# Feed-forward matmuls as seven block products of summed operands in place of eight

## The diff under test

The tokens are taken in pairs of blocks (a, b), the inner dimension and the output features in halves. Seven products P1 to P7 of blocks or of sums of blocks make the four output blocks C11, C12, C21, C22. A bank collects one product and then, by accumulation, the next; between them ScalarE copies a bank into its neighbour (`seed`) or into SBUF (`s5`, `u2`), and VectorE adds these back (`add12`, `add22`).

In the up part a group g is 256 features by 1024 tokens: 28 matmuls for 32. The sums of token blocks are made by GpSimd during the attention (`row_sum`), four of 128x512 for each of eight block pairs; the sums of weights by VectorE (`sums1`). ScalarE takes half of the absolute sums of W2. Gelu outputs of the second 1024 tokens go to DRAM (`spill`) and come back while the down part runs (`h_in`).

In the down part the token pairs q = 0 and 1 are made by eight classical block products, tile by tile as the weights come; the pairs 2 to 7 by seven products of 16 matmuls. VectorE makes the sums of weights (`sums2`, 16 of each kind, 128x512) and of gelu outputs (`sums_h`).

```diff
+PRODUCTS = ("P1", "P5", "P4", "P6", "P2", "P3", "P7")
...
+    def down_bank(q, name):
+        v, w = (pSS, pST) if q % 2 else (pW, pY)
+        return {"C11": v[:, 0:512], "C12": v[:, 512:1024],
+                "C21": w[:, 0:512], "C22": w[:, 512:1024]}[name]
...
+        def spill(u):
+            for par in range(2):
+                e.wait_ge(aG, 2 * (2 * u + 1) + 1 + par)
+                e.dma_start(out=h_scr[2 * u + par].rearrange("p k x -> p (k x)"),
+                            in_=hst[:, par, :]).then_inc(dHS[par], 16)
...
         res_in(0)
         res_in(1)
         for n in range(32):
+            if n in (0, 4, 12, 16):
+                q = {0: 0, 4: 1, 12: 2, 16: 3}[n]
+                down_product(e, q, "C22" if q < 2 else "P4")
+                h_in(q + 4)
             final_out(n)
             if n + 2 < 32:
...
+        def row_sum(name, p, k):
+            a, b = 8 * p + k, 8 * p + 4 + k
+            if name == "T1":
+                if k == 0:
+                    for t in range(8 * p, 8 * p + 8):
+                        turned(e, t)
+                    unit_filled(e, ("qk", 3) if p == 0 else own_unit(15))
...
+        def sums1(u):
+            w = w1c[u % 3]
+            e.wait_ge(sT1, u + 1)
+            e.tensor_tensor(w[:, 4, :], w[:, 2, :], w[:, 3, :], ALU.add).then_inc(sWA, 1)
+            e.wait_ge(sWA, 2 * u + 1)
+            e.tensor_tensor(w[:, 5, :], w[:, 4, :], w[:, 0, :],
+                            ALU.subtract).then_inc(sWA, 1)
+            e.tensor_tensor(w[:, 2, :], w[:, 0, :], w[:, 2, :], ALU.subtract)
+            e.wait_ge(sWA, 2 * u + 2)
+            e.tensor_tensor(w[:, 6, :], w[:, 1, :], w[:, 5, :],
+                            ALU.subtract).then_inc(sWS, 1)
...
+        def add12(g):
+            product(e, g, "P3")
+            e.wait_ge(aU2, g + 1)
+            b = up_bank(g, "C12")
+            e.tensor_tensor(b, b, u2[:, g % 2, :], ALU.add).then_inc(dC12, 1)
+        def add22(g):
+            product(e, g, "P7")
+            e.wait_ge(aS5, g + 1)
+            m = set_before(g)
+            if m is not None:
+                e.wait_ge(aG, 2 * m + 2)
+            e.tensor_tensor(up_bank(g, "C22"), up_bank(g, "C21"), s5[:, g % 2, :],
+                            ALU.add).then_inc(dC22, 1)
...
+        first, second = slice(0, 1024), slice(1024, 2048)
+        for g in range(1, NG):
+            if g == 18:
+                e.wait_ge(pTH, 1)
+                threshold(up_bank(18, "C22")[:, 0:1], 1, C_T2)
+            add12(g)
+            add22(g)
+            if g == 17:
+                e.wait_ge(sA2[0], 8)
+                e.wait_ge(sA2[1], 8)
+                e.tensor_reduce(cc(C_S2), cc(C_A2, 16), AX, ALU.add).then_inc(sTR, 1)
+            if g % 2 and g <= 27:
+                ternary1((g + 3) // 2)
+            elif g <= 28:
+                sums1(g // 2 + 1)
+            if g % 2 == 0 and 2 <= g <= 16:
+                abs_sum2(g - 1)
+            if g in (18, 22, 26):
+                ternary2((g - 18) // 4, first)
+            if g in (20, 24, 28):
+                ternary2((g - 20) // 4, second)
+            if 28 <= g < 31:
+                ternary2(g - 25, first)
+            if 29 <= g:
+                ternary2(g - 26, second)
+        for u in range(6, NU):
             ternary2(u)
...
+                e.wait_ge(sTWA, u + 1)
+                e.tensor_tensor(t2, w[:, 3, :], t1, ALU.subtract).then_inc(sTW, 1)
+            elif name == "T3":
+                e.tensor_tensor(w[:, 1, :], w[:, 3, :], w[:, 1, :],
+                                ALU.subtract).then_inc(sTW, 1)
+            else:
+                e.tensor_tensor(t4, w[:, 2, :], t2, ALU.subtract).then_inc(sTW, 1)
...
+        for u in range(NU):
+            sums2(u, "T1")
+        for u in range(NU):
+            sums2(u, "T2")
+        for name in ("S1", "S2", "S3", "S4"):
+            sums_h(2, name)
...
+            if q >= 2 and name == "C22":
+                e.wait_ge(aD5, q - 1)
+                e.tensor_tensor(res[:, n % 2, :], res[:, n % 2, :], ds5[:],
+                                ALU.add).then_inc(dRU, 1)
+                e.wait_ge(dRU, 2 * (q - 2) + 1)
+            if q >= 2 and name == "C12":
+                e.wait_ge(aDU, q - 1)
+                e.tensor_tensor(res[:, n % 2, :], res[:, n % 2, :], du2[:],
+                                ALU.add).then_inc(dRU, 1)
+                e.wait_ge(dRU, 2 * (q - 2) + 2)
+            down_product(e, q, name if q < 2 else LAST_OF[name])
             if n >= 2:
                 dO.wait_done(e, n - 2)
+            src = "C21" if q >= 2 and name == "C22" else name
+            e.tensor_tensor(osb[:, n % 2, :], down_bank(q, src), res[:, n % 2, :],
                             ALU.add).then_inc(dOE, 1)
+        for n in range(8):
+            out_part(n)
+        for u in range(NU):
+            sums2(u, "T3")
+        for u in range(NU):
+            sums2(u, "T4")
+        for q in range(2, 8):
+            more = q + 1 < 8
+            if more:
+                sums_h(q + 1, "S1")
+                sums_h(q + 1, "S2")
+                sums_h(q + 1, "S3")
+            out_part(4 * q)
+            out_part(4 * q + 1)
+            out_part(4 * q + 2)
+            if more:
+                sums_h(q + 1, "S4")
+            out_part(4 * q + 3)
...
+        def seed(g):
+            product(e, g, "P1")
+            if g == 2:
+                unit_emptied(e, ("wo", 30))
+            elif g:
+                e.wait_ge(aG, 2 * set_before(g) + 2)
+            e.copy(up_bank(g, "C21"), up_bank(g, "C11")).then_inc(aSD, 1)
+        def keep5(g):
+            product(e, g, "P5")
+            if g >= 2:
+                e.wait_ge(dC22, g - 1)
+            e.copy(s5[:, g % 2, :], up_bank(g, "C12")).then_inc(aS5, 1)
+        def keep_u2(g):
+            product(e, g, "P6")
+            if g >= 2:
+                e.wait_ge(dC12, g - 1)
+            e.copy(u2[:, g % 2, :], up_bank(g, "C21")).then_inc(aU2, 1)
+        def gelu(g, par):
+            u, p = g // 2, g % 2
+            j = 2 * u + par
+            if par:
+                product(e, g, "P4")
+                e.wait_ge(dC22, g + 1)
+            else:
+                e.wait_ge(dC12, g + 1)
...
+            seed(g)
+            keep5(g)
+            if g >= 2:
+                gelu(g - 1, 1)
+            keep_u2(g)
+            if g % 2 and g <= 15:
+                abs_sum2(g - 1)
+            gelu(g, 0)
+            if g == 0:
+                gelu(0, 1)
+        gelu(NG - 1, 1)
+        for q in range(2, 8):
+            down_product(e, q, "P1")
+            evicted(e, q - 2, "C21")
+            e.copy(down_bank(q, "C21"), down_bank(q, "C11")).then_inc(aDS, 1)
+            down_product(e, q, "P5")
+            if q > 2:
+                evicted(e, q - 1, "C22")
+            else:
+                e.wait_ge(dC22, NG)
+            e.copy(ds5[:], down_bank(q, "C12")).then_inc(aD5, 1)
+            down_product(e, q, "P6")
+            if q > 2:
+                evicted(e, q - 1, "C12")
+            else:
+                e.wait_ge(dC22, NG)
+            e.copy(du2[:], down_bank(q, "C21")).then_inc(aDU, 1)
...
+        def up(g, name):
+            u, p = g // 2, g % 2
+            m = set_before(g)
+            if name == "P1":
+                e.wait_ge(sT1, u + 1)
                 if g == 0:
                     unit_emptied(e, ("s", 31))
                 elif g == 2:
+                    unit_emptied(e, ("wo", 31))
+                else:
+                    e.wait_ge(aG, 2 * m + 1)
+            elif name == "P5":
+                e.wait_ge(sWS, u + 1)
+                if g == 0:
+                    e.wait_ge(gX, ROW_NO[("T3", 0, 3)])
+                elif g == 1:
+                    e.wait_ge(gX, 32)
+            elif name == "P4":
+                e.wait_ge(dC22, g + 1)
+            elif name == "P6":
+                e.wait_ge(aSD, g + 1)
+            elif name == "P3":
+                e.wait_ge(aS5, g + 1)
+            elif name == "P7":
+                e.wait_ge(aU2, g + 1)
+            elif name == "P2" and g == 18:
+                e.wait_ge(aG, 2 * m + 2)
+                e.wait_ge(sTR, 2)
+                e.matmul(up_bank(g, "C22")[:, 0:1], consts[:, C_ONES:C_ONES + 128],
+                         cc(C_S2), start=True, stop=True).then_inc(pTH, 1)
...
+        for blk in range(4):
+            for q in range(2):
+                for u in range(4 * blk, 4 * blk + 4):
+                    e.wait_ge(sT2, u + 1)
+                    if u == 0:
+                        e.wait_ge(aG, 2 * NG - 2 + 2 * q)
...
+        def down(q, name):
+            if name == "P1":
+                evicted(e, q - 2, "C11")
+                if q >= 4:
+                    for jh in range(2):
+                        dHL.wait_done(e, 2 * (q - 4) + jh)
+            elif name == "P5":
+                evicted(e, q - 2, "C12")
+                e.wait_ge(sH["S1"], q - 1)
+            elif name == "P6":
```

(219 more changed lines are left out.)

199 lines of the change are left out of this document (124 added, 75 removed).

## What the kernel has to compute

```python
xn = _layernorm(x, axis=-1)
x = x + _L0_attn_ref(xn, Wq, Wk, Wv, Wo, g_weight) + _L0_ffn_ref(xn, W1, b1, W2, b2)

def _L0_ffn_ref(x, W1, b1, W2, b2):          # x [2048, 1024] on each core
    h = jnp.einsum('bsd,fd->bsf', x, _ternary(W1)) + b1       # W1 [4096, 1024]
    h = jax.nn.gelu(h, approximate=False)
    return jnp.einsum('bsf,df->bsd', h, _ternary(W2)) + b2    # W2 [1024, 4096]

def _ternary(w):                              # values -1, 0, 1
    scale = jnp.maximum(jnp.mean(jnp.abs(w)), 1e-08)
    return jnp.clip(jnp.round(w / scale), -1.0, 1.0)
```

## The kernel as it stood

| | |
|---|---|
| time, median of 3 runs | 754.02 us (751.76 to 755.41) |
| profiled execution, slowest core's span | 749.4 us (cores 745.1 to 749.4) |
| TensorE matmul busy | 685.2 us, 91% |
| VectorE, ScalarE, GpSimd busy | 428.7, 234.7, 100.1 us |
| mean granted TensorE clock | 0.991 of full speed on both dies |
| chain that ended last | TensorE 82%, VectorE 7%, issue 5%, ScalarE 4%, DMA 2% |

### One profiled run, no edit

The page is one execution under the profiler, slowest core; times in us unless marked ns, Lnnn a source line. Parts: engine busy times, 40 slices in busy tenths (PEclk is TensorE's granted clock), DMA queues, the critical chain, the costliest instruction groups (busy, mean ns, idle before and its releaser), DMA issues.

```text
span 749.4 us, 11528 instructions; the slowest of 8 cores (745.1 to 749.4 us)
## 1 busy us (share of the span) xinstructions
PE 685.2 (91%) x3995; PEld 336.9 (45%) x4050; DVE 428.7 (57%) x644; ACT 234.7 (31%) x319; POOL 100.1 (13%) x131
## 2 busy tenths in 40 slices
PE   2767888987889889999999999999999999999998
PEld 1334554544445444444444444444444444444443
DVE  7677675879766567286564543541753554401563
ACT  3456565648656543123333233332000000000000
POOL 3112222234231212010000001010110000000000
PEclk9999999999999999999999999999999999999999
DMA  7884574756869525768857315341363876301774
GB/s 156 195 158 101 110 122 96 172 159 196 238 176 266 142 71 163 224 211 271 274 175 248 140 62 202 131 155 70 115 221 116 230 211 189 99 0 35 227 221 136
DMA packets 65415, 121.49 MB, mean 162 GB/s; under 512 B 22096, under 2 KB 28112, under 8 KB 65360
## 3 DMA queue, kind: packets, MB, share of 16 engines
q1 hardware_dynamic: 46752, 64.46, 29.6%
q0 software_dynamic: 18608, 56.30, 27.2%
HBM read 103.30 MB, written 16.78 MB: 160 GB/s over the span
## 4 chain that ended last, share of the span: by engine, by line
PE 82%; DVE 7%; issue 5%; ACT 4%; DMA 2%; DVEq 0%; POOL 0%; SPq 0%; ACTq 0%; POOLq 0%
PE pST L1243 8%; PE pSS L1243 7%; PE pW L1243 7%; PE pY L1265 7%; PE pSS L1265 7%; PE pW L1265 7%; PE pST L1265 7%; PE pY L1243 7%; PE pSS L1016 4%; PE pW L1173 3%; PE pW L1016 3%; PE pSS L1173 3%; PE pSS L1005 2%; ACT Am L958 2%; DVE rst L715 1%
## 5 line engine op out<-in xcount | busy, mean ns | idle before, releaser
L1265 PE MATMUL pW<-w2t,hT 128*128 128x512 bf16 x251 | 65.4, 379 | 0.3
L1265 PE MATMUL pY<-w2t,hT 128*128 128x512 bf16 x250 | 65.2, 379 | 0.4
L1265 PE MATMUL pSS<-w2t,hT 128*128 128x512 bf16 x251 | 65.3, 379 | 0.3
L1265 PE MATMUL pST<-w2t,hT 128*128 128x512 bf16 x251 | 65.3, 379 | 0.3
L525 POOL TENSOR_SCALAR_AFFINE_SELECT Am<-Am 128x1024 bf16<-128x1024 bf16 x32 | 36.2, 1130 | 203.3 <-ACT Am L958 203.3
L1243 PE MATMUL pST<-xnT,w1t 128*128 128x512 bf16 x272 | 61.5, 379 | 0.0
L1243 PE MATMUL pSS<-xnT,w1t 128*128 128x512 bf16 x256 | 57.9, 379 | 0.4 <-DVE consts L734 0.4
L1243 PE MATMUL pW<-xnT,w1t 128*128 128x512 bf16 x256 | 57.9, 379 | 0.0
L1243 PE MATMUL pY<-xnT,w1t 128*128 128x512 bf16 x240 | 54.2, 379 | 0.0
L748 DVE TENSOR_SCALAR w1t<-stg,consts 128x2048 bf16<-128x2048 f32 (+1 forms) x18 | 21.0, 1164 | 53.3 <-PE pY L1243 53.0
L518 POOL DMA_DIRECT2D stg<-w1r x32 | 25.1, 785 | 158.1 <-DVE w1t L751 145.4
(11 more groups left out here) (185 smaller groups left out, 1042.0 us busy)
## 6 DMA issues: line engine op xcount, KB each, us to landing
stg<-w1r POOLq DMA_DIRECT2D x32, 1024.0 KB, 7.3
stg<-w2r SPq DMA_DIRECT2D x16, 1024.0 KB, 8.5
stg<-w2r POOLq DMA_DIRECT2D x16, 1024.0 KB, 6.4
xr<-x SPq DMA_DIRECT2D x16, 512.0 KB, 5.7
res_scr<-rst SPq DMA_DIRECT2D x16, 512.0 KB, 4.2
res<-res_scr SPq DMA_DIRECT2D x32, 256.0 KB, 3.8
xs<-x SPq DMA_DIRECT2D x32, 256.0 KB, 4.3
out<-osb SPq DMA_DIRECT2D x32, 256.0 KB, 3.2
```

The costliest lines, as they stand in the source:

```text
L1265: return e.matmul(out_bank(n), hT[:, j, 128 * t:128 * t + 128], w2t[8 * dh + j // 4][:, j % 4, :], start=(j == 0), stop=(j == NJ - 1))
```

## On the chip

New time over old: 1.0756, so slower.

The kernel takes 810.72 us after the change (median; 807.34 us the lowest), 754.71 us before beside it: a ratio of 1.0756, 95% interval 1.0707 to 1.0805, slower.

The account below looks back on a forecast made before the run. The prediction took TensorE to bound the kernel where the change acts, with VectorE and ScalarE queues it now waits for. Its terms, -48.3 + 8 + 44 + 2, sum to about 6 us: 757 us, range 738 to 774.

Parts of the forecast that it names:

- The matmuls removed: Feed-forward stage: up part 1,024 to 896 matmuls, down part 1,024 to 928, removing 48.3 us, all on the path.
- "Slower", 757 us: Whole kernel: -48.3 + 8 + 44 + 2, about 6 us more; 757 us, slower given a chance of 0.46.
- GpSimd's sums "perhaps 2 us": Attention stage: GpSimd's sums cost perhaps 2 us.
- The up part, 8 us: Up part: VectorE has about 10 us of work per 12 us of matmuls; 8 us of TensorE waits expected.
- this one was foreseen: Last blocks of the up part: some of the 8 us of waits, as the second layer's loads are late.
- Between the parts, 44 us: Up part's end through pair 2: late W2 tiles and VectorE's queue hold TensorE; loss 44 us.
- 58 predicted: Between the parts: the last W2 threshold pair is done about 58 us after the up part ends.
- (79): Pair 2, the first by seven products: its first product may start near 79 us, after VectorE's 19 us of sums.
- (123): Pair 2: ends near 123 us where 79 would be ideal, T3 and T4 coming behind all eight outputs.
- 64 sums at 0.42 us, 27 us: VectorE between the parts: weight sums at about 0.42 us each, 32 of them before the first output bank is emptied.
- eight outputs at 3.6 us, 29 us: VectorE ahead of sums T3 and T4: eight outputs, 3.6 us each, slowed by a 2 MB reload.
- The clock as a cause of its own: Rival for three edits together: lower granted clock is the common cause; one edit gives most, all at most about 25 us.

Follow-up runs that it names:

- three of the edits together: GpSimd's sums and VectorE's sums of W2 blocks left out, even load for W2's absolute sums ahead of the stores, against the changed kernel: 762.61 us, ratio 1.0126 to the kernel before.

## Looking back

### Why the prediction was wrong

The main cause: the seven products took 224 matmuls, 48.3 us, off TensorE, and put work on VectorE, ScalarE, GpSimd and the loads that TensorE had to wait for, which cost 101 us. By stages, the attention got 16.4 us longer, TensorE lost 32.6 us more than before in the up part and 52.1 us more in the down part, there nearly all before and in the third token pair, the first that is made by seven products; 16.4 + 32.6 + 52.1 - 48.3 is 52.8 us, near the 56 us measured (810.7 for 754.7 us). With four of these burdens taken away together (GpSimd's sums, VectorE's sums of W2 blocks, the reloads and adds of six outputs with a 2 MB reload put behind them, and a load put ahead of two stores) the same products took 746.1 us, ratio 0.9926 to the kernel before. That kernel leaves out needed work; it shows what the burdens cost and is no version to use.

**The matmuls removed: right.** 1,024 became 896 and 928, and from the fourth pair on a pair takes 24.2 us at full clock, as 112 matmuls do.

**"Slower", 757 us: the side was right, the size was not.** It was a small difference of two large terms, +54 and -48, and each of the three losses was set too low: 2, 8 and 44 us, where 16.4, 32.6 and 52.1 were measured.

**GpSimd's sums "perhaps 2 us": the step with the largest relative error.** They cost 16.4 us in the attention; with them left out the attention ended at 290.9 us for 306.3, and the kernel took 790.6 us. The forecast looked for GpSimd's own time, of which there was plenty, and not at what it does to VectorE. VectorE's bf16 sums with both inputs in SBUF were held up while GpSimd made its sums: the 128x128 form went from 240 to 679 ns in the mean, and one of them lasted 2.46 us, to the end of two GpSimd sums of 1.17 us; VectorE's 128x512 forms with one input in a PSUM bank kept their 0.69 and 0.68 us. The page "SBUF — State Buffer" of the Trainium skill, section "Who interferes with whom", says that a VectorE instruction with two SBUF inputs contends with a GpSimd instruction that reads SBUF, for a pair of ports that is locked by one of them at a time; the trace agrees, and shows that two in a row are waited for (2.46 us).

**The up part, 8 us: mis-sized, it lost 32.6 us.** The forecast compared sums of busy time (10 of 12 us for VectorE) and missed the order in SyncE's queue. The load for ScalarE's absolute sum stood behind two stores that wait for gelu; ScalarE waited 6.4 us for it, and the copy that TensorE needs came behind that, a wait of TensorE of 5.7 us. With that load alone put ahead of the stores the up part took 224.9 us for 237.1. Of the 21.5 us still lost, the core looked at shows about 16 us as waits: 6.0 us at the last group (256 features by 1024 tokens) for a W2 tile (this one was foreseen), 5.1 and 2.4 us at the first groups for ScalarE's copies, the rest smaller. The 5.1 us at the third group are of the same kind: ScalarE stood still for 5.9 us for the first load of its absolute sums, which that order does not change. Moving this one as well was not tried.

**Between the parts, 44 us: the right place, and nearly the size, 52.1 us.** On the slowest core the last W2 tile was ready 57 us after the up part's end (58 predicted), the third pair began at 77 us (79), and ended at 133 us (123). What the sum lacked: the last product's wait of 12.0 us, since two outputs of the pair stand in VectorE's queue behind 32 more sums of W2 blocks; and the clock. The granted clock was 0.86 from 551 to 700 us, where TensorE idled for up to 15 us at a time; 16 matmuls behind such a wait took 5.2 to 5.4 us for 3.6, about 1.7 us for each wait, since the first of them came every 0.43 us, at the level of 1.2 GHz. The sums themselves were quicker than foreseen, 0.34 us for 0.42.

**What of it is VectorE's sums, and what the reloads.** The forecast priced both: 64 sums at 0.42 us, 27 us, and eight outputs at 3.6 us, 29 us. The sums took 21.8 us, the eight outputs 32.0 (median of the cores), of which VectorE idled 14.1 us for the reloads of what it adds to them, up to 6.6 us behind a 2 MB reload of gelu outputs. Left out alone, the sums of W2 blocks shortened the down part by 13.7 us. With these and GpSimd's sums left out and the late load put ahead, taking away the reloads of six outputs and their two adds each, with that 2 MB reload put behind them, gave another 18.5 us. Both thus count; how the 18.5 us divide between reloads, adds and the 2 MB reload was not tried. With eight classical products in the whole down part, 96 matmuls more, the kernel took 795.2 us for 810.7: in the down part the change lost more than it saved.

**The clock as a cause of its own: no.** The mean granted clock fell from 0.99 to 0.94, but three of the edits together, each on another wait, shortened the stages by 44.1 us, no less than the sum of what each gave alone in its stage (15.4, 12.2 and 13.7 us). The clock adds to the waits; it does not make them. What it adds can be counted in the trace, as matmuls that follow one another at 0.43 us for 0.2155 with no wait between: 5.4 us in the up part and 9.6 us in the down part (medians of the cores), beside 24.6 and 41.9 us of waits. In the kernel before there was none.

What is left: with four burdens away the down part still takes 20.7 us more than its matmuls. In the median 13.6 us of it are waits, 5.0 to 6.6 us before the last product of the third pair and most of the rest for W2 tiles, and 5.5 us are matmuls at the lower clock level. With eight classical products, where W2 tiles are the main wait, the down part took 11.7 us more than its matmuls. Whether another order of loads and sums would keep the saving was not tried.

### What to carry to other kernels

A product saved on a full TensorE is worth its time only if the operand sums that replace it are ready: add up, for the stretch where the new scheme starts, all that the serving engine does in its own order between the last input and the first product, its reloads included, and not the busy share of the stage. Sums put on an idle engine can stop a busy one; look for instructions of the busy engine whose longest time is far above their median. When two terms of 50 us nearly cancel, the forecast is as uncertain as their sum, and each wait missed pushes it to one side.

### What the runs showed of the hardware

GpSimd's 128x512 bf16 sum takes 1.17 us, and a VectorE sum with a median of 0.215 us lasted 2.46 us beside two of them; the mean of 30 went from 240 to 679 ns, while VectorE's 128x512 forms with one input in a PSUM bank kept their 0.69 and 0.68 us. A 128x512 bf16 sum on VectorE takes 0.34 us in a row of 16 (5.45 us). After a wait of TensorE of 15 us, 16 matmuls took 5.4 us for 3.6. A 1 MB reload of gelu outputs took 9.8 us from issue to landing (median). Two of them took SyncE 5.8 us to issue and the store behind them 3.1 us, where 0.3 is usual; VectorE waited 6.6 us for the small reload issued next.
